# A Sturm bisection that shares its sign count between VectorE and ScalarE

### What does this kernel compute?

```python
def _L0_gnn_ref(...):
    agg = einsum('nm,bmd->bnd', A_hat, features)
    h = relu(_batchnorm(agg.reshape(-1, d) @ W1.T + b1, g1, be1))
    return _batchnorm(h @ W2.T + b2, g2, be2).reshape(b, n, -1)

def _L1_gnn_ref(features, A, W1, b1, W2, b2):
    L_norm = d_inv_sqrt[:, None] * (diag(deg) - A) * d_inv_sqrt[None, :]
    _, U = jnp.linalg.eigh(L_norm)                 # 128 x 128
    agg = einsum('mn,bnd->bmd', U.T, features)
    return einsum('nm,bmd->bnd', U, relu(agg @ W1 + b1) @ W2 + b2)

x = layernorm(x + L0(x, adj))
x = layernorm(x + L1(x, adj))
x = layernorm(x + L2(x, adj))     # graph attention over 256 edges
x = layernorm(x + L3(x, adj))     # two graph convolutions, then LSTMs over windows of 1 to 4
```

### What was edited?

ScalarE takes the sign of the first 40 rows from each end, with one instruction per probe that also sums the 80 signs, as soon as VectorE's chain has passed row 40. VectorE still compares and sums the other 48 rows (50 row places, as the two halves now lie apart and each has room for row 64), adds its two parts and the 40, and subtracts half of ScalarE's sum. ScalarE's four counts stand at fixed places in its program: ahead of group 8 of layer 0's first loop, in steps 1 and 13 of the second, in step 13 of the third.

```diff
+SHARE = 40
-        pivots = whh_sb[...][:, 0:N * PROBES]
+        SEG = (MID + 1) * PROBES
+        pivots = whh_sb[...][:, 0:2 * SEG]
+        halves = pivots.rearrange("p (h x) -> p h x", h=2)
...
+            left_over = halves[:, :, SHARE * PROBES:SEG]
+            link(v.memset(pivots[:, SEG + (MID - 1) * PROBES:2 * SEG], 1.0))
             for ps in range(PASSES):
...
+                    if i == SHARE:
+                        dve.wait_ge(s_vec, up)
+                        v.memset(sc(60), 0.0).then_inc(s_rows, 1)
...
-                link(v.tensor_scalar(pivots, pivots, 0.0, None, ALU.is_lt))
-                link(v.tensor_reduce(cnt, pivots.rearrange("p (i w) -> p w i", w=PROBES), AX.X, ALU.add))
+                link(v.tensor_scalar(left_over, left_over, 0.0, None, ALU.is_lt))
+                link(v.tensor_reduce(parts2, left_over.rearrange("p h (i w) -> p h w i", w=PROBES), AX.X, ALU.add))
+                link(v.scalar_tensor_tensor(out=cnt, in0=parts2[:, 0, :], scalar=float(SHARE), in1=parts2[:, 1, :],
+                                            op0=ALU.add, op1=ALU.add))
+                dve.wait_ge(s_signs, ps + 1)
+                link(axpy(cnt, signs[:, ps % 2, 0:PROBES], -0.5, cnt))
...
+            def count_signs(ps):                       # on ScalarE
+                act.wait_ge(s_rows, ps + 1)
+                act.wait_ge(a0["step"], 2)
+                for w in range(PROBES):
+                    ins = a.activation(spare[w].rearrange("p (h i) -> p h i", h=2), halves[:, :, w:SHARE * PROBES:PROBES],
+                                       ACT.Sign, bias=least[:, 0:1], accum_out=signs[:, ps % 2, w:w + 1])
+                ins.then_inc(s_signs, 1)
...
             for s in range(G + 1):                     # layer 0, first loop
                 if s < G:
                     g = s
+                    if g == 8:
+                        count_signs(0)
                     act.wait_ge(a0["agg"], g + 1)
...
             for s in range(G + 1):                     # second loop
+                if s in (1, 13):
+                    count_signs(1 if s == 1 else 2)
...
                 if s:                                  # third loop
                     g = s - 1
+                    if g == 12:
+                        count_signs(3)
```

More of the change, by code:

```diff
@@ L155, in build @@
         shifted = wih_sb[:, :, :].rearrange("p s c -> p (s c)")[:, 0:N * PROBES]
-        pivots = whh_sb[:, :, :].rearrange("p s c -> p (s c)")[:, 0:N * PROBES]
+        SEG = (MID + 1) * PROBES
+        pivots = whh_sb[:, :, :].rearrange("p s c -> p (s c)")[:, 0:2 * SEG]
+        halves = pivots.rearrange("p (h x) -> p h x", h=2)
         qdn = sb("qdn", N)
@@ L183, in build @@
         tot = sb("tot", 8)
+        signs = sb("signs", 2, 16)
+        least = sb("least", 1)
         junk = feed[1]
@@ L237, in build @@
         s_act, s_acta = sem("act_done"), sem("act_asked")
+        s_rows, s_signs = sem("pivot_rows_done"), sem("signs_summed")
         def stage_sems(prefix, names):
@@ L426, in _ @@
             gp.tensor_tensor(VTn, V, mt[:, :], ALU.mult).then_inc(wy["scaled"], 1)
+            gp.memset(least[:, :], 1.2e-38).then_inc(a0["step"], 1)
             gp.memset(half[:, :], -0.5).then_inc(a0["step"], 1)
-            l0_steps = [1]
+            l0_steps = [2]
             def l0_link(ins):
@@ L696, in _, with pv @@
             sh = shifted.rearrange("p (i w) -> p i w", w=PROBES)
-            pv = pivots.rearrange("p (i w) -> p i w", w=PROBES)
+            def pv(i):
+                at_ = i * PROBES if i <= MID else SEG + (N - 1 - i) * PROBES
+                return pivots[:, at_:at_ + PROBES]
+            left_over = halves[:, :, SHARE * PROBES:SEG]
+            link(v.memset(pivots[:, SEG + (MID - 1) * PROBES:2 * SEG], 1.0))
             probe, cnt, cnt2 = sg[:, 64:64 + PROBES], sg[:, 80:80 + PROBES], sg[:, 48:48 + PROBES]
+            parts2 = sg[:, 0:32].rearrange("p (h w) -> p h w", h=2)[:, :, 0:PROBES]
             for ps in range(PASSES):
@@ L703, in _ @@
                                      probe.unsqueeze(1).to_broadcast([N, N, PROBES]), ALU.subtract))
-                dn = did(v.tensor_copy(pv[:, 0, :], sh[:, 0, :]))
-                up = did(v.tensor_copy(pv[:, N - 1, :], sh[:, N - 1, :]))
+                dn = did(v.tensor_copy(pv(0), sh[:, 0, :]))
+                up = did(v.tensor_copy(pv(N - 1), sh[:, N - 1, :]))
                 for i in range(1, MID + 1):
@@ L708, in _ @@
                     dve.wait_ge(s_vec, dn)
-                    r_dn = did(v.reciprocal(cnt, pv[:, i - 1, :]))
+                    r_dn = did(v.reciprocal(cnt, pv(i - 1)))
                     dve.wait_ge(s_vec, up)
                     if b >= MID:
-                        r_up = did(v.reciprocal(cnt2, pv[:, b + 1, :]))
+                        r_up = did(v.reciprocal(cnt2, pv(b + 1)))
                     dve.wait_ge(s_vec, r_dn)
-                    dn = did(axpy(pv[:, i, :], cnt, noff2[:, i:i + 1], sh[:, i, :]))
+                    dn = did(axpy(pv(i), cnt, noff2[:, i:i + 1], sh[:, i, :]))
                     dve.wait_ge(s_vec, r_up)
                     if b > MID:
-                        up = did(axpy(pv[:, b, :], cnt2, noff2[:, b + 1:b + 2], sh[:, b, :]))
+                        up = did(axpy(pv(b), cnt2, noff2[:, b + 1:b + 2], sh[:, b, :]))
+                    if i == SHARE:
+                        dve.wait_ge(s_vec, up)
+                        v.memset(sc(60), 0.0).then_inc(s_rows, 1)
                 need(dn)
-                link(axpy(pv[:, MID, :], cnt2, noff2[:, MID + 1:MID + 2], pv[:, MID, :]))
-                link(v.tensor_scalar(pivots, pivots, 0.0, None, ALU.is_lt))
-                link(v.tensor_reduce(cnt, pivots.rearrange("p (i w) -> p w i", w=PROBES), AX.X, ALU.add))
+                link(axpy(pv(MID), cnt2, noff2[:, MID + 1:MID + 2], pv(MID)))
+                link(v.tensor_scalar(left_over, left_over, 0.0, None, ALU.is_lt))
[4 more added lines that the diff above has]
+                link(axpy(cnt, signs[:, ps % 2, 0:PROBES], -0.5, cnt))
                 if ps == 0:
@@ L1212, in _ @@
                              ).then_inc(s_scaled, 1)
+            spare = [t[:, 0:2 * SHARE] for t in (qdn, qup, rdn, rup, hot, zup, Z, gam, ZT, U, UT)]
+            spare += [feed[0][:, k * N:k * N + 2 * SHARE] for k in range(4)]
+            def count_signs(ps):
[5 more added lines that the diff above has]
+                ins.then_inc(s_signs, 1)
             def hid(g, j):
```

### What does the profiler show before the change?

One profiled execution on the slowest core, in us unless ns is written; L12 is line 12 of the kernel. 1 busy time (PEld: TensorE's weight loads), 2 busy tenths in 40 slices (PEclk: granted clock), 3 DMA queues, 4 the chain that ended last, 5 costly groups with the idle time before them and its releaser, 6 DMA issues.

```text
span 1302.7 us, 19190 instructions
## 1 busy us (share of the span) xinstructions
PE 1031.3 (79%) x4529; PEld 759.8 (58%) x4529; DVE 932.0 (72%) x4341; ACT 662.9 (51%) x2099; POOL 235.9 (18%) x793
## 2 busy tenths in 40 slices
PE   5777777777779567710498999598999999999996
PEld 4565666666665224610265899377874444667885
DVE  6877877777779999999668554567655435455776
ACT  3555555555549796300154444011779645555555
POOL 5434444444430000000000000000000000000196
PEclk9999999999999898755599899699999999999999
DMA  5000000000000000001000000000000000000013
GB/s 157 1 1 1 2 1 1 2 2 1 2 1 1 1 1 1 1 1 65 0 1 0 1 0 1 1 0 0 1 0 1 1 0 1 1 1 1 1 41 89
DMA packets 11663, 12.37 MB, mean 9 GB/s; under 512 B 688, under 2 KB 9136, under 8 KB 11312
## 3 DMA queue, kind: packets, MB, share of 16 engines
q1 hardware_dynamic: 11568, 11.37, 2.9%
HBM read 7.17 MB, written 4.19 MB: 9 GB/s over the span
## 4 chain that ended last, share of the span: by engine, by line
PE 49%; DVE 32%; ACT 13%; issue 5%; DVEq 0%; POOL 0%; ACTq 0%; POOLq 0%
PE bank L1793 12%; PE bank L1801 8%; PE bank L1473 7%; DVE whh_sb L544 6%; DVE sg L709 3%; ACT colw L1204 3%; ACT sm L1207 3%; DVE sg L712 2%; PE bank L1693 2%; DVE RT L544 2%; ACT VR L1198 2%; PE bank L1659 2%; PE bank L1704 2%; ACT OT L1416 2%; PE bank L1670 2%
## 5 line engine op out<-in xcount | busy, mean ns | idle before, releaser
L1473 PE MATMUL bank<-RT 128*128 128x128 f32 (+62 forms) x504 | 173.7, 443 | 88.5 <-DVE RT L544 77.4
L1473 PEld LDWEIGHTS bank<-RT 128*128 128x128 f32 x504 | 126.2, 311 | 136.4 <-DVE RT L544 134.3
L1793 PE MATMUL bank<-H,wih_sb 128*128 128x256 f32 (+2 forms) x624 | 203.0, 474 | 2.1 <-ACT OT L1416 2.1
L1416 ACT ACTIVATE OT<-bank,bsum 128x256 f32<-128x256 f32 (+2 forms) x312 | 150.4, 565 | 92.9 <-PE bank L1801 78.1
L1793 PEld LDWEIGHTS bank<-H,wih_sb 128*128 128x128 f32 x624 | 117.4, 190 | 79.2 <-issue 49.0
L482 POOL TENSOR_TENSOR lnt<-stx 128x16 f32<-128x16 f32 x3 | 1.0, 336 | 697.4 <-DVE stx L1120 697.4
L1801 PE MATMUL bank<-OT,whh_sb 128*128 128x256 f32 (+2 forms) x384 | 113.8, 439 | 3.7 <-DVE OT L1109 3.7
L544 DVE SCALAR_TENSOR_TENSOR whh_sb<-sg,noff,wih_sb 128x15 f32<-128x15 f32 x504 | 95.0, 230 | 0.4
L1801 PEld LDWEIGHTS bank<-OT,whh_sb 128*128 128x128 f32 x384 | 72.0, 190 | 39.1 <-issue 13.6
L1473 PE MATMUL bank<-RT,buf 128*128 128x127 f32 (+62 forms) x252 | 84.5, 433 | 1.1 <-DVE buf L544 0.4
L1209 ACT ACTIVATE colw<-buf,mt 128x1 f32<-128x1 f32 x126 | 37.2, 295 | 81.2 <-POOL mt L423 81.2
(11 more groups left out here) (476 smaller groups left out, 2422.7 us busy)
## 6 DMA issues: line engine op xcount, KB each, us to landing
out<-X SPq DMA_DIRECT2D x16, 256.0 KB, 2.6
wih_sb<-wih SPq DMA_DIRECT2D x1, 1024.0 KB, 6.1
whh_sb<-whh SPq DMA_DIRECT2D x1, 1024.0 KB, 8.4
mat<-mats SPq DMA_DIRECT2D x1, 704.0 KB, 4.5
adj_sb<-adj SPq DMA_DIRECT2D x1, 64.0 KB, 1.8
adjT_sb<-adj_t SPq DMA_DIRECT2D x1, 64.0 KB, 2.1
X<-x SPq DMA_DIRECT2D x4, 0.5 KB, 10.3
col<-cols SPq DMA_DIRECT2D x1, 23.0 KB, 1.8
```

What stands on the lines that cost most here:

```text
L1416: ins = a.activation(cut(to, w), cut(gate_bank(w, h, j), w), GATE_FN[j], bias=bsum[:, 4 * (w - 1) + j:4 * (w - 1) + j + 1])
L1473: return t.matmul(dst, column.to_broadcast([N, N]), sel, start=True, stop=True)
L1793: ins = t.matmul(cut(gate_bank(w, h, j), w), wih_sb[:, w - 1, j * D:(j + 1) * D], x_in, start=(w < SKIPS or i == 0 or j in (0, 2)), stop=( ...
```

### How fast was the old version?

| what | value |
|---|---|
| median of 3 runs | 1306.88 us (1304.06 to 1308.15) |
| the profiled execution's own time, its span | 1304.46 us, 1302.7 us |
| VectorE busy, whole span | 932.0 us (72%) |
| TensorE busy, whole span | 1031.3 us (79%) |
| ScalarE busy, whole span | 662.9 us (51%) |
| VectorE busy between 440 and 560 us | 118.7 of 120 us |
| granted TensorE clock, 470-500, 500-530, 530-560, 560-650 us | 0.98, 0.91, 0.66, 0.50 |

### What did the forecast say?

VectorE's bisection and eigenvectors were taken to bound the kernel. A 6.2 us loss in pass 0 against 5.7 us saved in the other three passes gave +0.5 us; the forecast was 1307.0 us, range 1302.0 to 1310.5 us.

### What happened to the run time?

New time over old: 1.0016, so close to no change.

The changed kernel took 1306.72 us (median of 20 runs, 1306.3 to 1308.61), and the kernel before, run beside it 20 times, 1304.3 us (1302.86 to 1308.2). The ratio is 1.0016 with a 95% interval of 1.0009 to 1.0023: slower by about 2 us. The profiled execution, 1308.54 us as timed, was one of the longer of these 20 and has a span of 1306.8 us.

What follows compares the result with a forecast made beforehand.

Steps and rivals of the forecast that it cites:

- a loss of 6.2 us in pass 0: End of pass 0: VectorE, waiting for pass 0's matmul, goes on at 445.6 instead of 439.36 us, its own saving included.
- 5.7 us saved in passes 1 to 3: Passes 1 to 3 need no TensorE and ScalarE's sums are ready before the chain ends, so they save 5.7 us.
- The forecast's way to a faster kernel: Layer 0's first loop makes up its delay before pass 0's matmul; all four passes save, 1299.5 us; chance of faster 0.20.
- The step that ScalarE's lateness in the other passes costs nothing: Passes 1 to 3: ScalarE's waiting, some 16 us in pass 1, only delays layer 0, done long before the eigenvectors.
- The price of ScalarE's count: Pass 0 on ScalarE: 15 sign instructions of 80 elements, each a little under 0.28 us, take 4.1 us.
- The wait for row 40: Ahead of group 8 in layer 0's first loop: ScalarE stands 3.4 us, from 412.46 to about 415.8 us.
- The delay of TensorE: Layer 0's first loop ends 7.5 us later; TensorE's last products start at 443.2 instead of 435.73 us, pass 0's matmul behind.
- The saving per pass: VectorE's count in each pass: shorter count less added instructions and wait nets about 1.9 us, if ScalarE's sums are in time.

### Why was the prediction right, and where its terms were off?

The forecast was no change: 1307.0 us beside a median of 1306.88, from a loss of 6.2 us in pass 0 against 5.7 us saved in passes 1 to 3. (That sum is +0.5 us and would make 1307.4 on this median.) Measured were 1306.72 us, in runs whose kernel before took 1304.3: a ratio of 1.0016 (1.0009 to 1.0023), inside the 0.3% that was called no change, but about 2 us on the slow side. That the two absolute times agree to 0.3 us is luck: the median of 1306.88 came from 3 runs and lay 2.6 us above that of 20, about as much as the change then cost. The mechanism was right; the sizes of its terms were not, and one term was missing.

**The main cause.** Sharing the count shortens VectorE's work in each of the bisection's four passes, but pass 0 loses more than its share, because its result alone has to go through TensorE. ScalarE, which paces layer 0's first loop, stops in it to wait until VectorE's chain has passed row 40, and then to count; TensorE's in-order program has pass 0's matmul behind that loop's last product. VectorE stood 11.31 us there, against 0.48 before, and went on 8.74 us later. Moving nothing but this matmul three groups earlier on TensorE brought the kernel from 1306.72 to 1296.99 us, 0.9941 (0.9925 to 0.9958) of the kernel before. Counting pass 0 on VectorE alone brought 1299.61 us; sharing pass 0 alone cost 8.2 us (1312.4 beside 1304.18). The forecast's way to a faster kernel, that the first loop makes up its delay ahead of this matmul, did not come: the delay grew from 9.57 us at group 8 to 10.23 at the last products.

**The step that ScalarE's lateness in the other passes costs nothing** held nearly. The prediction read that layer 0 ends long before the eigenvectors need it. VectorE did not wait for ScalarE's sums in passes 1 to 3. ScalarE stood 16.37 us in pass 1, where some 16 were forecast, and in the fastest kernel of this study, that of 1296.99 us, GpSimd still came to its products behind layer 0 at 572.15 us, where it was 533.84 before the change. What was missed: with layer 0 go GpSimd's seven products, those for the reflectors' matrix, which moved from pass 3 into VectorE's eigenvector work behind the passes and made its small instructions there take 0.50 in place of 0.26 us. That part, from the end of pass 3 to the copy that closes it, took 32.15 us in place of 30.75; where only pass 0 was shared, the products stayed in pass 3 and it took 30.74. As they had cost pass 3 some 0.6 us before, their move costs about 0.8 us net.

**The price of ScalarE's count** was too low: 4.1 us for the 15 sign instructions, one for each probe, put a little under a 128-wide copy's 0.28 us each; they took 6.18 us, 0.41 each. Reading neighbouring elements in place of every fifteenth took an instruction to 0.346 us, and the identity in place of the sign left it at 0.416. So the stride made up about 0.066 us of it and the function nothing. The Trainium skill's page "SBUF — State Buffer", section "Door 1: The DMA port swizzle", says that SBUF has lines of 16 bytes and that each access which goes to a new line pays a penalty. The reads here, 60 bytes apart, agree in direction, with 66 ns over 80 elements; the page gives no figure for it. For an instruction whose bias is a pointer to one value per partition, as here, the Trainium skill's page "ScalarE: Activation LUTs", section "What ACT_TABLE_LOAD costs", gives about 280 ns and 0.833 ns per element, of which about 93 ns are for that operand. That makes an estimated 347 ns for 80 elements, and the trace with neighbouring reads has 346. The copy that served as the price has no such bias; no run here took the bias away, so its share is not shown.

**The wait for row 40** was nearly right: ScalarE was forecast to stand 3.4 us, from 412.46 to about 415.8 us, until VectorE's chain had row 40, and the signs began at 415.85. ScalarE came 0.7 us earlier to it in this profile, so the wait reads 4.08 us. With the count one group later the wait was 0.68 us, VectorE went on 4.11 us earlier, and the time was 1304.15 us, as before the change (0.9997, 0.9987 to 1.0006).

**The delay of TensorE** was put at 7.5 us, and it was 10.23: 9.57 from ScalarE's late copy of group 8, and the rest came behind it, as TensorE then ran at a lower clock and ScalarE waited for its products. The windows of the changed kernel (stretch, its length, busy us of TensorE, weight loads, VectorE, ScalarE and GpSimd, then the granted clock) show the clock behind the 10.70 us of idleness, and ScalarE's timeline such a wait:

```profile
411.00:422.00 11.00, 0.96 (x9) 0.77 (x7) 10.96 (x78) 6.92 (x33) 0.00 (x0) 0.69 0.00 1
422.00:427.00 5.00, 4.34 (x8) 2.27 (x9) 5.00 (x36) 5.00 (x15) 0.00 (x0) 0.50 0.00 0
...
429.48 0.69 ACT L1263 ACTIVATE H<-bank,col 128x512 f32<-128x512 f32 x1 [0.33 <-PE bank L1557]
```

At 0.50 of full speed, which is the 1.2 GHz level, four matmuls of the first product took 3.78 us; at the full level four such took 1.98. In the kernel before, the granted clock was 1.00 in both stretches.

**The saving per pass**, of VectorE's shorter count, was put at 1.9 us and came out at 2.1 to 2.2 in passes 1 and 2. Pass 3 gained 2.75, as GpSimd's products no longer ran in it. The two large instructions fell from 4.63 to 2.00 us, as estimated; the two small ones took 0.17 us each, not 0.22.

Together, in these traces: +2.5 us in pass 0 against the forecast, -1.3 in passes 1 to 3, +1.4 in the eigenvector part, so 2.6 us more than forecast. The two main terms were both put too small, the loss by more. Their errors partly cancelled: with the loss as measured and the saving as forecast these traces would show +4.4 us, just over 0.3%.

### What carries over to other kernels?

Work given to an engine that is half idle still stops its program: look not at its idle time but at who waits for its next instruction, and follow that through the in-order queues to the path that sets the end. When a result crosses engines, its place in the receiver's program counts as much as its time; here one matmul moved ahead of three groups was worth 9.7 us, more than the 7.02 us that sharing gained in the three passes without it. When a whole stage moves later because it has slack, see also what it will run beside.

### What was not expected of the hardware?

A sign with its accumulator over 80 elements at a stride of 60 bytes took 0.412 us on ScalarE, at neighbouring addresses 0.346 us. The sign needed no table load of its own: the kernels before and after the change have seven each, of 1.28 us.

While GpSimd multiplied 128x128 tiles, VectorE's 64-wide products went from 0.26 to 0.50 us. Here such work moved by 49 us, and its cost went from pass 3 to the eigenvector part.
